# Gate row moved ahead of the first scores, the first query copied by halves, and one token tile normalised on ScalarE, in an attention and mixture-of-experts block

## The chip, the cores and the metric

The kernel is one program that runs on all 8 cores of one Trainium2 chip, with no exchange between them. Each core computes 128 of the 1024 output tokens. The metric is the device time of the slowest core, in microseconds (us). Three runs of the kernel before gave 156.57, 158.11 and 175.96 us, median 158.11 us.

## The reference, cut to what matters

```python
mod = (silu(c) @ wmod).reshape(2, 6, 1, 256)      # sa, ca, ga, sb, cb, gb: shift, scale, gate, twice
ga = (2 * (ga >= 0) - 1) * maximum(abs(ga), 0.25)  # the gate row of the attention half; gb alike
h = layernorm(x) * (1 + ca) + sa                   # x: (2, 512, 256)
q, k, v = split(h @ Wqkv.T)                        # 16 heads of 128
w = softmax(q @ k.T * 128 ** -0.5)
x = x + ga * ((w @ v) @ Wout.T)
h = layernorm(x) * (1 + cb) + sb
r = softmax(top_k(h @ gate_w, 8))                  # 64 experts, 8 for each token
x = x + gb * sum(r * ((silu(h @ gate_proj) * (h @ up_proj)) @ down_proj))
```

## The kernel before, in words

**Tiling.** A core holds the 512 tokens of its batch as four tiles of 128: tile 0 is its own (`x_own`), tiles 1 to 3 (`x_rest`) are only keys and values. The 16 heads go in four groups `g` of four heads `j`. Keys are never projected: the query is multiplied by the key weights instead (`query_key`), and the result is multiplied with the transposed normalised tokens (`keys_hi`, `keys_lo`). Products that need full precision are made in three passes of a high and a low part (`three_pass`), and so most tensors exist as a pair: ScalarE (ACT) rounds the high part, VectorE (DVE) or GpSimd (POOL) subtracts it to get the low part.

**Engines and order.** Each engine runs its own list of instructions in the order in which it is written, and the lists meet only at semaphores (`wait_ge`, `then_inc`). Nothing else orders the work. SP issues nearly all the loads, in written order, on one queue. The parts of the list that matter here are these.

- PE (TensorE), lines 1141 to 1172: four dummy products, transposes of tile 0, the shift and scale columns of the modulation (`columns` with `wmod_shift_a`, L982; `scale_column`, L971), two products of `x_own` with the identity (L1137, which starts the output bank with the residual, and L1155, whose result nobody reads), the query of group 0 (`first_query`, L1011), transposes of tiles 1 to 3 (L1160), `query_key(0)` (L1027), the query of group 1 (`query(1)`, L1001), the scores of heads 0 to 2 (`scores`, L963 to L965, six instructions for each head), `query_key(1)`, the scores of head 3, the gate row (`gate_row_part`, L987, four instructions). Then the loop over groups begins: transposes of the probabilities of a head (`transpose_probs`, L1055), then the scores of the same head of the next group.
- ACT, lines 586 to 615: the modulation columns (L587, L591), the two halves of `h_own` (L595), the copy of the query (`q_copy`, L501), the high part of the keys (L600), the high part of `query_key` (`qk_high`, L509), and the exponentials (`exponent`, L518).
- DVE, lines 794 to 826: statistics of the four tiles (L703, L708, L711), their normalisation (`normalise`, L716), the low parts of keys (L813) and of `query_key` (`qk_low`, L732), the maxima of the scores (`maximum`, L739), and, at its end, the copy of the gate row (`copy_gate`, L772). After that the loop takes the low parts of the transposed probabilities (`pt_low`, L748).
- POOL: the reciprocal roots of the variances (`layernorm_rstd`, L436), the low part of the tokens (L464), and the division of the probabilities by their row sum (`normalise`, L406).

**Waits around the change.** `query(g)` needs its weights (`wq_loaded`) and the query bank free. `query_key(g)` needs `wk_loaded` and the copied query. `scores(0, j)` needs the low part of the keys and, for head 0, each half of `qk_low(0)`. `transpose_probs(0, 0)` needs the first half of `qk_low(1)`, and `transpose_probs(0, 2)` needs `pt_low(0, 0)`, since they share a bank.

**Banks.** There are 8 banks of 512 fp32 columns. The query goes into `head_bank` (bank 6), `query_key` into the two `wide_bank` (banks 4 and 5), the scores of head j into bank j, and the gate row into bank 6.

**Loads.** SP issues, in this order: own tokens, shift columns, tiles 1 and 2, tile 3, the two halves of the first query weights, `wk(0)`, `wq(1)`, `wk(1)`, the gate columns `wmod_gate_a` (L372), the router, `wvo(0)`, and so on. Weights of a group are 512 KB for `wq` and 512 KB for `wk`, the gate columns 256 KB.

Of the kernel before, what the change touches and what calls it, by code (L numbers as in the profile page):

```python
# [7 lines left out]
ALU = mybir.AluOpType  # L8
# [43 lines left out]
def build_program():  # L52
# [17 lines left out]
    with ctx:  # L70
        def sem(name):
            return ctx.enter_context(nc.semaphore(name))
# [148 lines left out]
        rstd_done, xn_done = sem("rstd_done"), sem("xn_done")  # L221
        xt_ready = sem("xt_ready")
        xt_own_ready, h_own_done = sem("xt_own_ready"), sem("h_own_done")
        keys_hi_done, keys_lo_done, xn_hi_done, xn_lo_done = sem("keys_hi_done"), sem("keys_lo_done"), sem("xn_hi_done"), sem("xn_lo_done")
        q_ready, q_copied = sem("q_ready"), sem("q_copied")
        qk_ready, qk_hi_done, qk_lo_done = sem("qk_ready"), sem("qk_hi_done"), sem("qk_lo_done")
        s_ready, max_done, exp_done, inv_done, norm_done = sem("s_ready"), sem("max_done"), sem("exp_done"), sem("inv_done"), sem("norm_done")
# [66 lines left out]
        def _(sp):  # L294
# [200 lines left out]
        def _(act):  # L495
# [89 lines left out]

            act.wait_ge(shift_a_ready, 1)
            nc.scalar.activation(cols_a[:, 0:DC, :], column_view(shift_bank, 1), ACT.Copy).then_inc(cols_a_done, 1)  # L587
            act.wait_ge(one_ready, 1)
            for c in range(DC):
                act.wait_ge(scale_a_ready, c + 1)  # L590
                nc.scalar.activation(cols_a[:, DC + c, :], scale_bank[c][:, 0:2], ACT.Identity,  # L591
                                     bias=one_col[:, 0:1]).then_inc(cols_a_done, 1)
                act.wait_ge(xt_own_ready, c + 1)
                act.wait_ge(cols_a_done, c + 2)
# [105 lines left out]
        def _(dve):  # L700
# [114 lines left out]

            qk_low(0)
            maximum(0, 0)
            maximum(0, 1)
# [6 lines left out]
            invert(0, 3)  # L825
            copy_gate(0, gate_a_bank[:, 0:DIM])
            for g in range(HG):
# [132 lines left out]
        def _(pe):  # L960
# [5 lines left out]

            def scale_column(i):

                pe.wait_ge(wmod_scale_loaded, 16)
                for c in range(DC):  # L970
                    last = nc.tensor.matmul(scale_bank[i][:, 0:COL], wmod_scale_a[:, 0, c, i * P:(i + 1) * P], silu_c[:, c, 0:COL],  # L971
                                            start=(c == 0), stop=(c == DC - 1))
                last.then_inc(scale_a_ready, 1)

# [14 lines left out]
            def query(g):  # L989
                pe.wait_ge(wq_loaded[g % 2], 16 * (g // 2 + 1))  # L990
                if g < 3:

                    pe.wait_ge(q_copied, g)
                else:

                    pe.wait_ge(o_lo_done, g - 2)
                if g == 2:
                    pe.wait_ge(rows_copied, 1)
                for j in range(GH):
                    for c in range(DC):  # L1000
                        last = nc.tensor.matmul(head_bank[:, j * P:(j + 1) * P], wq_of(g, c, j), h_own[:, c, :],  # L1001
                                                start=(c == 0), stop=(c == DC - 1))
                last.then_inc(q_ready, 1)

            def first_query():

                for c in range(DC):
                    pe.wait_ge((wq_half_loaded, wq_loaded[0])[c], 16)
                    pe.wait_ge(h_own_done, c + 1)
                    for j in range(GH):  # L1010
                        last = nc.tensor.matmul(head_bank[:, j * P:(j + 1) * P], wq_of(0, c, j), h_own[:, c, :],  # L1011
                                                start=(c == 0 and j == 0), stop=(c == DC - 1), skip_group_check=True)
                last.then_inc(q_ready, 1)

            def query_key(g):
                pe.wait_ge(wk_loaded[g % 2], 16 * (g // 2 + 1))
                pe.wait_ge(q_copied, g + 1)
                if g == 1:
# [6 lines left out]
                for c in range(DC):  # L1025
                    for j in range(GH):
                        last = nc.tensor.matmul(wide_bank[c][:, j * P:(j + 1) * P], wk_of(g, j, c),  # L1027
                                                q_t[:, j * P:(j + 1) * P], start=True, stop=True)
                    last.then_inc(qk_ready, 1)
# [120 lines left out]
            pe.wait_ge(silu_c_done, 1)  # L1150
            columns(shift_bank, wmod_shift_a, 1, wmod_shift_loaded, shift_a_ready)
            for i in range(DC):
                scale_column(i)
            residual()
            nc.tensor.matmul(bank[4][:, 0:DIM], ident[:], x_own[:], start=True, stop=True)  # L1155
            first_query()
            for t in range(1, KT):
                pe.wait_ge(xn_done, t + 1)
                for c in range(DC):
# [44 lines left out]

            pe.wait_ge(xn_done, KT + 1)
            for c in range(DC):
# [133 lines left out]
```

## Time and profile before

| what | us |
|---|---|
| median of three runs | 158.11 |
| fastest of them | 156.57 |
| the profiled execution, its own time | 156.46 |
| its span (slowest core, core 4) | 154.9 |
| spans of the eight cores | 153.7 to 154.9 |
| PE busy | 149.3 |
| DVE, ACT, POOL busy | 103.3, 98.8, 69.6 |

The span runs from the first to the last instruction of a core. The 1.56 us between span and time lie around it. The profiled core is the slowest, core 4; the other seven cores' traces of the same execution can be read as well. PE's granted clock is full on every core.

### The profile page before, as it was taken

To read this page: it belongs to the slowest core of one execution; us is meant where nothing else is said; L and a number is where in the kernel's file an instruction comes from. 1 tells how busy PE (TensorE), PEld (TensorE's weight loads), DVE (VectorE), ACT (ScalarE), POOL (GpSimd) and SP (SyncE) were. 2 spreads that over 40 slices of the span, in tenths; PEclk is the share of its full clock that TensorE was granted. 3 is DMA by queue.
4 is the path that set the end of the run, shared out by engine and by line. 5 is a ranking of instruction groups with operands and counts; after the bars stand their busy time and mean duration, and the time that the engine had idled before them with its cause. 6 is when DMAs were issued, how large, how long until landed. Compare 5 with 4: busy or idle time off the path is not lost.

```text
span 154.9 us, 3293 instructions; the slowest of 8 cores (153.7 to 154.9 us)
## 1 busy us (share of the span) xinstructions
PE 149.3 (96%) x951; PEld 135.3 (87%) x951; DVE 103.3 (67%) x228; ACT 98.8 (64%) x175; POOL 69.6 (45%) x54
## 2 busy tenths in 40 slices
PE   6898899999999999999999999999999999999994
PEld 3586888888898889988898898999999999999993
DVE  0356255892057711567249947499999999999963
ACT  3537355669475696756778255896888987746320
POOL 2120093489999599999999300095000000000040
PEclk9999999999999999999999999999999999999999
DMA  5798999999996000399997003999999500000001
GB/s 47 220 308 283 341 318 337 320 325 344 331 339 271 4 6 0 89 352 311 242 319 281 3 2 89 279 305 325 330 336 342 244 4 0 0 0 4 0 2 34
DMA packets 8337, 29.77 MB, mean 192 GB/s; under 512 B 1024, under 2 KB 1664, under 8 KB 7808
## 3 DMA queue, kind: packets, MB, share of 16 engines
q1 hardware_dynamic: 8032, 29.30, 59.2%
q10 hardware_dynamic: 288, 0.26, 0.5%
q8 instruction: 8, 0.13, 0.3%
q14 instruction: 9, 0.07, 0.2%
HBM read 29.43 MB, written 0.13 MB: 191 GB/s over the span
## 4 chain that ended last, share of the span: by engine, by line
PE 88%; DMA 7%; SPq 2%; issue 1%; DVE 0%; DVEq 0%
PE bank L1232 7%; PE bank L1233 7%; PE bank L1241 7%; DMA wqk<-wqk 7%; PE bank L965 5%; PE bank L963 5%; PE bank L964 5%; PE bank L1075 5%; PE bank L1074 5%; PE bank L1081 5%; PE bank L1055 5%; PE bank L1097 4%; PE bank L1001 4%; PE bank L1027 3%; PE bank L1260 3%; PE bank L1261 3%
## 5 line engine op out<-in xcount | busy, mean ns | idle before, releaser
L721 DVE TENSOR_TENSOR gu_lo<-gu,we_hi 128x768 fp32r<-128x768 f32 x24 | 26.2, 1096 | 0.0
L563 ACT ACTIVATE we_hi<-gu 128x768 fp32r<-128x768 f32 x32 | 25.3, 845 | 0.0
L1232 PE MATMUL bank<-we_hi,h_hi 128*128 128x384 f32 x64 | 22.8, 356 | 0.0
L1233 PE MATMUL bank<-gu_lo,h_hi 128*128 128x384 f32 x64 | 21.6, 338 | 0.0
L492 POOL TENSOR_TENSOR down<-down,gates 128x768 f32<-128x768 f32 x1 | 1.8, 1835 | 41.3 <-DVE down_lo L726 41.3
L406 POOL TENSOR_TENSOR probs<-probs,row_inv 128x512 f32<-128x512 f32 x16 | 16.3, 1046 | 4.7 <-DVE row_inv L744 4.7
L1241 PE MATMUL bank<-we_hi,h_lo 128*128 128x384 f32 x64 | 16.4, 338 | 0.0
L906 DVE SCALAR_TENSOR_TENSOR hidden<-bank,routing,silu_g 128x96 f32<-128x96 f32 x64 | 15.6, 301 | 1.0 <-ACT silu_g L682 1.0
L518 ACT ACTIVATE probs<-bank,neg_max 128x512 f32<-128x512 f32 x16 | 11.0, 687 | 8.2 <-DVE neg_max L739 8.2
L748 DVE TENSOR_TENSOR pt_lo<-bank,pt_hi 128x512 fp32r<-128x512 f32 x16 | 10.7, 687 | 7.3 <-ACT pt_hi L526 7.2
L675 ACT ACTIVATE ht_hi<-bank 128x384 fp32r<-128x384 f32 x15 | 7.4, 493 | 12.8 <-PE bank L1252 12.7
L428 POOL TENSOR_TENSOR gu_lo<-gu,we_hi 128x768 fp32r<-128x768 f32 x8 | 14.6, 1849 | 0.0
L739 DVE TENSOR_REDUCE neg_max<-bank 128x1 f32<-128x512 f32 x16 | 11.0, 688 | 4.2 <-PE bank L965 4.2
L963 PE MATMUL bank<-keys_hi,qk_hi 128*128 128x512 f32 x32 | 13.8, 430 | 0.0
L1074 PE MATMUL bank<-pt_hi,xn_hi 128*128 128x512 f32 x32 | 12.7, 398 | 0.0
L965 PE MATMUL bank<-keys_hi,qk_lo 128*128 128x512 f32 x32 | 12.6, 394 | 0.0
L570 ACT ACTIVATE down_hi<-down 128x768 fp32r<-128x768 f32 x15 | 12.6, 845 | 0.0
L964 PE MATMUL bank<-keys_lo,qk_hi 128*128 128x512 f32 x32 | 12.5, 392 | 0.0
L1075 PE MATMUL bank<-pt_hi,xn_lo 128*128 128x512 f32 x32 | 12.5, 391 | 0.0
L526 ACT ACTIVATE pt_hi<-bank 128x512 fp32r<-128x512 f32 x16 | 9.2, 598 | 5.1 <-PE bank L1055 5.1
L1232 PEld LDWEIGHTS bank<-we_hi,h_hi 128*128 128x128 f32 x64 | 12.0, 188 | 0.4 <-issue 0.3
L1233 PEld LDWEIGHTS bank<-gu_lo,h_hi 128*128 128x128 f32 x64 | 12.1, 189 | 0.0
(147 smaller groups left out, 362.6 us busy)
## 6 DMA issues: line engine op xcount, KB each, us to landing
gu<-experts SPq DMA_DIRECT2D x16, 768.0 KB, 14.1
down<-experts SPq DMA_DIRECT2D x16, 384.0 KB, 14.7
wvo<-wvo SPq DMA_DIRECT2D x4, 1024.0 KB, 10.1
wqk<-wqk SPq DMA_DIRECT2D x7, 512.0 KB, 11.0
wmod_b<-wmod SPq DMA_DIRECT2D x1, 768.0 KB, 9.9
wqk<-wqk SPq DMA_DIRECT2D x2, 256.0 KB, 6.9
wmod_scale_a<-wmod ACTq DMA_DIRECT2D x1, 256.0 KB, 5.5
wmod_shift_a<-wmod SPq DMA_DIRECT2D x1, 256.0 KB, 5.3
```

Source lines behind the costliest of these rows:

```text
L406: nc.gpsimd.tensor_tensor(probs[g % 2][:, j, :], probs[g % 2][:, j, :], row_inv[:, col:col + 1].broadcast_to([P, SEQ]), ALU.mult).then_inc ...
L563: nc.scalar.activation(we_hi[n % EARLY][:, part, :], gu[n % PLACES][:, part, :], ACT.Copy).then_inc(we_hi_done[part], 1)
L721: nc.vector.tensor_tensor(gu_lo[n % PLACES][:, part, :], gu[n % PLACES][:, part, :], we_hi[n % EARLY][:, part, :].bitcast(F32), ALU.subtra ...
L906: nc.vector.scalar_tensor_tensor(out=hidden[n % 2][:, part], in0=up_bank[n % 2][:, part], scalar=routing[:, ex:ex + 1], in1=silu_g[n % 2][ ...
L963: nc.tensor.matmul(dst, hi, moving_hi, start=start, stop=False)
L964: nc.tensor.matmul(dst, hi, moving_lo, start=False, stop=False)
L965: return nc.tensor.matmul(dst, lo, moving_hi, start=False, stop=stop)
L1074: nc.tensor.matmul(wide_bank[c][:], xn_hi[:, k, d], hi, start=(k == 0), stop=False)
L1075: nc.tensor.matmul(wide_bank[c][:], xn_lo[:, k, d], hi, start=False, stop=False)
L1232: nc.tensor.matmul(bank_cols, h2_hi[:, c, :], we_hi[n % EARLY][:, part, cols], start=(c == 0), stop=False)
L1233: nc.tensor.matmul(bank_cols, h2_hi[:, c, :], gu_lo[n % PLACES][:, part, cols], start=False, stop=False)
L1241: last = nc.tensor.matmul(bank_cols, h2_lo[:, c, :], we_hi[n % EARLY][:, part, cols], start=False, stop=(c == DC - 1))
```

## The change

The diff has five parts.

- **Loads.** The gate columns are loaded before `wq(1)` instead of behind `wk(1)`.
- **Columns by halves in turn.** PE makes shift half 0, scale half 0, shift half 1, scale half 1 (`column`), and ACT copies each as it comes, so that the first half of `h_own` needs only the first two. The product L1155 is taken out.
- **First query in halves.** Heads 0 and 1 go to bank 6, heads 2 and 3 to bank 5; ACT copies each pair by itself, and `query_key(0)` waits for the second pair only ahead of its head 2.
- **Tile 1 on ScalarE.** DVE makes one new small operation, `mean_rstd`, which is minus the mean times the reciprocal root for tile 1, and ACT normalises tile 1 with scale and bias. DVE normalises tiles 2 and 3 as before.
- **Order on PE.** Behind `query_key(0)` come now the gate row, the scores of heads 0 and 1, `query(1)`, the scores of head 2, `query_key(1)`, the scores of head 3. The gate row goes to bank 3, so head 3's scores wait for its copy. On DVE the gate row is copied between `qk_low(0)` and the first maximum; on ACT the high part of the tokens comes before the exponentials, and the copy of the second query after the second exponential.

```diff
+        mean_rstd = sb(ctx, "mean_rstd", [P, 1])
-        shift_bank, scale_bank, gate_a_bank = wide_bank[1], (head_bank, bank[3]), head_bank
+        shift_bank, scale_bank, gate_a_bank = (wide_bank[1], bank[2]), (head_bank, bank[3]), bank[3]
+        first_query_bank = (head_bank, wide_bank[1])
...
             load_wk(0)
+            sp.dma_start(wmod_gate_a[:].rearrange("p c d -> p (c d)"), wmod_in[GATE_A]).then_inc(wmod_gate_loaded, 16)
             load_wqk(1)
-            sp.dma_start(wmod_gate_a[:].rearrange("p c d -> p (c d)"), wmod_in[GATE_A]).then_inc(wmod_gate_loaded, 16)
...
-            act.wait_ge(shift_a_ready, 1)
-            nc.scalar.activation(cols_a[:, 0:DC, :], column_view(shift_bank, 1), ACT.Copy).then_inc(cols_a_done, 1)
             act.wait_ge(one_ready, 1)
             for c in range(DC):
+                act.wait_ge(shift_a_ready, c + 1)
+                nc.scalar.activation(cols_a[:, c, :], shift_bank[c][:, 0:2], ACT.Copy).then_inc(cols_a_done, 1)
                 act.wait_ge(scale_a_ready, c + 1)
...
-            q_copy(0)
+            act.wait_ge(mean_rstd_done, 1)
+            nc.scalar.activation(xn[:, 1, :], x_rest[:, 0, :], ACT.Identity, scale=rstd[:, 1:2],
+                                 bias=mean_rstd[:, 0:1]).then_inc(xn_act_done, 1)
+            act.wait_ge(q_half_ready, 1)
+            nc.scalar.activation(q_t[:, 0:2 * P], first_query_bank[0][:, 0:2 * P], ACT.Copy, scale=SCALE).then_inc(q_half_copied, 1)
+            act.wait_ge(q_ready, 1)
+            nc.scalar.activation(q_t[:, 2 * P:4 * P], first_query_bank[1][:, 0:2 * P], ACT.Copy, scale=SCALE).then_inc(q_copied, 1)
...
             qk_high(0)
+            act.wait_ge(xn_act_done, 1)
+            act.wait_ge(xn_done, KT - 1)
+            nc.scalar.activation(xn_hi[:], xn[:], ACT.Copy).then_inc(xn_hi_done, 1)
+            exponent(0, 0)
+            exponent(0, 1)
             q_copy(1)
-            act.wait_ge(xn_done, KT)
-            nc.scalar.activation(xn_hi[:], xn[:], ACT.Copy).then_inc(xn_hi_done, 1)
-            for j in range(3):
-                exponent(0, j)
+            exponent(0, 2)
             qk_high(1)
             exponent(0, 3)
...
-            normalise(1, KT - 1, 2, rest, own_norm)
+            dve.wait_ge(rstd_done, 2)
+            nc.vector.tensor_scalar(mean_rstd[:], mean_var[:, 1, 0:1], rstd[:, 1:2], -1.0, ALU.mult, ALU.mult).then_inc(mean_rstd_done, 1)
+            normalise(2, KT - 1, 2, rest, own_norm)
             normalise(KT - 1, KT, 3, rest, own_norm)
...
             qk_low(0)
+            copy_gate(0, gate_a_bank[:, 0:DIM])
             maximum(0, 0)
...
-            copy_gate(0, gate_a_bank[:, 0:DIM])
...
             query_key(0)
-            query(1)
-            for j in range(3):
-                scores(0, j)
-            query_key(1)
-            scores(0, 3)
             pe.wait_ge(wmod_gate_loaded, 16)
             for c in range(DC):
                 last = gate_row_part(gate_a_bank, wmod_gate_a[:], c)
             last.then_inc(rows_ready, 1)
+            scores(0, 0)
+            scores(0, 1)
+            query(1)
+            scores(0, 2)
+            query_key(1)
+            pe.wait_ge(rows_copied, 1)
+            scores(0, 3)
```

## Rows read from the trace of the kernel before

**Rows 1.** The page: PE busy tenths and GB/s by fortieths of the span

```profile
PE   6898899999999999999999999999999999999994
GB/s 47 220 308 283 341 318 337 320 325 344 331 339 271 4 6 0 89 352 311 242 319 281 3 2 89 279 305 325 330 336 342 244 4 0 0 0 4 0 2 34
```

**Rows 2.** Chain that ended last, core 4, first 36 us: start us, us, what

```profile
4.65 10.99 DMA wqk<-wqk
15.88 2.02 PE bank L1001 x16
...
17.91 0.23 PE bank L963
...
22.02 1.78 PE bank L1027 x16
...
25.19 0.86 PE bank L987 x4
26.05 0.44 PE bank L1055 x4
...
29.71 0.44 PE bank L1055 x4
```

**Rows 3.** Spans and clocks of cores 6 and 7

```profile
core 6: 154.3 us, clock 1.000
core 7: 154.5 us, clock 1.000
```

**Rows 4.** Waits of PE on core 4: us in total, times, longest

```profile
PE bank L1001 <- DMA wqk<-wqk: 1.0, 1, 1.0
PE bank L1149 <- DVE xn L716: 0.4, 1, 0.4
```

**Rows 5.** Timeline of core 7, PE and DVE: start us, us, engine, line

```profile
10.33 0.59 PE L1155 MATMUL bank<-x_own,ident 128*128 128x256 f32 x2
10.76 1.95 PE L1011 MATMUL bank<-h_own,wqk 128*128 128x128 f32 x16
13.54 2.02 PE L1027 MATMUL bank<-q_t,wqk 128*128 128x128 f32 x16
15.40 1.84 PE L1001 MATMUL bank<-h_own,wqk 128*128 128x128 f32 x15
...
11.60 1.31 DVE L716 TENSOR_SCALAR xn<-x_rest,mean_var,rstd 128x256 f32<-128x256 f32 x3
...
15.56 1.64 DVE L732 SCALAR_TENSOR_TENSOR qk_lo<-bank,cols_a,qk_hi 128x512 fp32r<-128x512 f32 x2
```

**Rows 6.** Timeline of core 4 around the query, the keys and the first probabilities

```profile
8.90 0.46 ACT L595 ACTIVATE h_own<-bank,cols_a 128x128 f32<-128x128 f32 x1
...
10.97 0.15 DVE L711 TENSOR_SCALAR var_eps<-mean_var 128x1 f32<-128x1 f32 x1
...
11.27 0.69 POOL L436 TENSOR_TENSOR rstd<-var_eps,minus_half 128x1 f32<-128x1 f32 x1 [0.20 <-DVE var_eps L711]
...
12.04 0.60 ACT L501 ACTIVATE q_t<-bank 128x512 f32<-128x512 f32 x1 [1.97 <-PE bank L1011]
...
14.93 1.59 DVE L732 SCALAR_TENSOR_TENSOR qk_lo<-bank,cols_a,qk_hi 128x512 fp32r<-128x512 f32 x2
...
14.98 0.69 ACT L509 ACTIVATE qk_hi<-bank,cols_a 128x512 fp32r<-128x512 f32 x1 [0.20 <-PE bank L1027]
...
28.16 0.69 DVE L748 TENSOR_TENSOR pt_lo<-bank,pt_hi 128x512 fp32r<-128x512 f32 x1
```

**Rows 7.** The chain on core 7: the first transposes of probabilities

```profile
25.51 0.44 PE bank L1055 x4
```

**Rows 8.** The load of the gate columns: KB each, us to landing; its issue

```profile
wmod_gate_a<-wmod SPq DMA_DIRECT2D x1, 256.0 KB, 11.7
...
5.93 0.48 SPq L372 DMA_DIRECT2D wmod_gate_a<-wmod  x1
```

**Rows 9.** Landing of `wk(0)`, issued on core 4 at 3.87 us

```profile
DMA to landing us min/median/max: 8.4/8.4/8.4
```

More of the change, by code:

```diff
@@ L221, in build_program @@
         rstd_done, xn_done = sem("rstd_done"), sem("xn_done")
-        xt_ready = sem("xt_ready")
+        xt_ready, mean_rstd_done, xn_act_done = sem("xt_ready"), sem("mean_rstd_done"), sem("xn_act_done")
         xt_own_ready, h_own_done = sem("xt_own_ready"), sem("h_own_done")
@@ L225, in build_program @@
         q_ready, q_copied = sem("q_ready"), sem("q_copied")
+        q_half_ready, q_half_copied = sem("q_half_ready"), sem("q_half_copied")
         qk_ready, qk_hi_done, qk_lo_done = sem("qk_ready"), sem("qk_hi_done"), sem("qk_lo_done")
@@ L593, in _ @@
                 act.wait_ge(xt_own_ready, c + 1)
-                act.wait_ge(cols_a_done, c + 2)
+                act.wait_ge(cols_a_done, 2 * (c + 1))
                 nc.scalar.activation(h_own[:, c, :], bank[c][:, 0:P], ACT.Identity, scale=cols_a[:, DC + c, 0:1],
                                      bias=cols_a[:, c, 0:1]).then_inc(h_own_done, 1)
-            q_copy(0)
+            act.wait_ge(mean_rstd_done, 1)
[5 more added lines that the diff above has]
+            nc.scalar.activation(q_t[:, 2 * P:4 * P], first_query_bank[1][:, 0:2 * P], ACT.Copy, scale=SCALE).then_inc(q_copied, 1)
             for c in range(DC):
@@ L965, in three_pass, with column @@
                 return nc.tensor.matmul(dst, lo, moving_hi, start=False, stop=stop)
-            def scale_column(i):
-                pe.wait_ge(wmod_scale_loaded, 16)
+            def column(i, banks, w, loaded, ready):
+                pe.wait_ge(loaded, 16)
                 for c in range(DC):
-                    last = nc.tensor.matmul(scale_bank[i][:, 0:COL], wmod_scale_a[:, 0, c, i * P:(i + 1) * P], silu_c[:, c, 0:COL],
+                    last = nc.tensor.matmul(banks[i][:, 0:COL], w[:, 0, c, i * P:(i + 1) * P], silu_c[:, c, 0:COL],
                                             start=(c == 0), stop=(c == DC - 1))
-                last.then_inc(scale_a_ready, 1)
+                last.then_inc(ready, 1)
             def columns(dst, w, mods, loaded, ready):
@@ L996, in query @@
                     pe.wait_ge(o_lo_done, g - 2)
-                if g == 2:
-                    pe.wait_ge(rows_copied, 1)
                 for j in range(GH):
@@ L1010, in first_query @@
                     for j in range(GH):
-                        last = nc.tensor.matmul(head_bank[:, j * P:(j + 1) * P], wq_of(0, c, j), h_own[:, c, :],
-                                                start=(c == 0 and j == 0), stop=(c == DC - 1), skip_group_check=True)
+                        last = nc.tensor.matmul(first_query_bank[j // 2][:, j % 2 * P:(j % 2 + 1) * P], wq_of(0, c, j), h_own[:, c, :],
+                                                start=(c == 0 and j % 2 == 0), stop=(c == DC - 1), skip_group_check=True)
+                        if c == DC - 1 and j == 1:
+                            last.then_inc(q_half_ready, 1)
                 last.then_inc(q_ready, 1)
@@ L1016, in query_key @@
                 pe.wait_ge(wk_loaded[g % 2], 16 * (g // 2 + 1))
-                pe.wait_ge(q_copied, g + 1)
+                if g == 0:
+                    pe.wait_ge(q_half_copied, 1)
+                else:
+                    pe.wait_ge(q_copied, g + 1)
                 if g == 1:
@@ L1026, in query_key @@
                     for j in range(GH):
+                        if g == 0 and c == 0 and j == 2:
+                            pe.wait_ge(q_copied, 1)
                         last = nc.tensor.matmul(wide_bank[c][:, j * P:(j + 1) * P], wk_of(g, j, c),
@@ L1150, in _ @@
             pe.wait_ge(silu_c_done, 1)
-            columns(shift_bank, wmod_shift_a, 1, wmod_shift_loaded, shift_a_ready)
             for i in range(DC):
-                scale_column(i)
+                column(i, shift_bank, wmod_shift_a, wmod_shift_loaded, shift_a_ready)
+                column(i, scale_bank, wmod_scale_a, wmod_scale_loaded, scale_a_ready)
             residual()
-            nc.tensor.matmul(bank[4][:, 0:DIM], ident[:], x_own[:], start=True, stop=True)
             first_query()
             for t in range(1, KT):
-                pe.wait_ge(xn_done, t + 1)
+                if t == 1:
+                    pe.wait_ge(xn_act_done, 1)
+                else:
+                    pe.wait_ge(xn_done, t)
                 for c in range(DC):
@@ L1202, in _ @@
             gate_row_part(gate_b_bank, wmod_b[:, 2], 0)
-            pe.wait_ge(xn_done, KT + 1)
+            pe.wait_ge(xn_done, KT)
             for c in range(DC):
```

## The prediction

> **What bounds the kernel now.** I read the page's busy shares first, then the chain of waits, then PE's own waits, then the cores side by side. PE is busy 149.3 of 154.9 us by the table above, and its row of tenths shows no hole behind the first slices [rows 1]. So a change can help only by closing a hole of PE or by taking work off it. Past the dummy products, PE's only waits with a releaser on core 4 are 0.4 us for the first normalised tile and 1.0 us ahead of `query(1)`, for the load of `wq(1)` [rows 4]. The chain says the same: the load of `wq(1)` lands at 4.65 + 10.99 = 15.64 us, `query(1)` starts at 15.88, and from there to the loop PE follows PE [rows 2]. From the first transposes of probabilities on, at 26.05 us on core 4, all of PE's work is in an order that the change leaves alone. So I take that start, call it T, as the one number that the change moves, and the end of the span moves with it, if no other engine comes late.
>
> But the hole is core 4's. On core 7, second slowest at 154.5 us [rows 3], `query(1)` starts at 15.40, right behind `query_key(0)` (13.54 + 1.78, a group's 16 products taking 1.78 us in the chain [rows 2, 5]). That core has no DMA hole there, and its T is 25.51 us [rows 7]. The time is that of the slowest core, so what counts is what the change gives core 7 once core 4 has stepped back.
>
> **The change part by part.**
>
> *Order on PE.* Pieces of work by the chain [rows 2]: the scores of one head (22.02 - 17.91) / 3 = 1.37 us, a query or a `query_key` 1.78, the gate row 0.86. The sum is the same in both orders. What differs is the work that stands behind `query_key(0)` and what it needs. Before: `query(1)`, which needs `wq(1)`. After: the gate row (0.86), then scores that need both halves of `qk_low(0)`. Then T = end of the second half of `qk_low(0)` + 0.1 (semaphore; an estimate: POOL's 11.27 stands 0.15 behind DVE's 10.97 + 0.15 [rows 6]) + 0.7 (the second half of head 0's scores) + 3 x 1.37 + 2 x 1.78 = that end + 8.47. With upstream work unmoved: core 4, 14.93 + 1.59 + 8.47 = 24.99 against 26.05, a gain of 1.06; core 7, 15.56 + 1.64 + 8.47 = 25.67 against 25.51, a loss of 0.16 [rows 2, 5, 6, 7]. So by itself the reorder trades a load wait of some cores for a short DVE wait of all.
>
> *L1155 taken out.* Two instructions, 10.76 - 10.33 = 0.43 us of PE on the path on core 7 [rows 5], since the query followed at once. On core 4 it hid in a wait, worth 0 there.
>
> *Columns in turn.* Same eight and eight products; one more small copy on ACT, which sits idle there; the first `h_own` half comes up to 0.45 us earlier, but PE reaches the query no earlier than its own list allows. I count 0.
>
> *Query in halves.* `q_copy` took 0.60 us, 12.04 to 12.64 on core 4 [rows 6]; ahead of `query_key(0)` there is thus a semaphore's time at least. Two copies of 256 columns cost ACT perhaps 0.4 each, the first beside PE's last four products, so the wait for the copy goes: 0.1 to 0.3 us.
>
> *Tile 1 on ScalarE.* DVE loses one of three operations (1.31 / 3 = 0.44 [rows 5]) and gains `mean_rstd`, about 0.15, like the other operation of one column [rows 6]. ACT gains one operation of 256 columns, bounded by 0.46 (128 columns, same form) and 0.69 (512 columns) [rows 6], and I take 0.57, between them. It stands on ACT's list ahead of the query copy. On core 4 it would run from about 11.4 to 12.0, and the first query half is ready four products before the whole (12.04 less 4 x 0.11, 11.6), so it delays that copy by 0.4 us; the copies would end near 12.65, where the one copy ended before. The tile-3 transposes are not helped: they wait for POOL's third root, 11.27 + 0.69 = 11.96 [rows 6], and then for DVE's last normalisation, as before. So on core 4 this part gives about 0, and on core 7, where statistics came late as well, the transposes end at about 13.25 instead of 13.46. `query_key(0)` then starts 0.25 us earlier on core 7, and the high part of the keys, no longer behind the whole copy, lets `qk_low(0)` end about 0.45 earlier (0 to 0.5 are the bounds).
> The rows have 0.44 us for a tile on DVE [rows 5] and at least 0.46 on ACT [rows 6]. "ScalarE: Activation LUTs" of the Trainium skill, in its rules for kernel authors, says to use VectorE for additions and multiplications; by its fit (186 ns, 93 for each pointer operand, 0.833 for each column) the ACT operation would be an estimated 0.59 us. By it the sum is the same, since DVE's share is not what ends last.
>
> *Gate load ahead.* 256 KB before `wq(1)` at 283 GB/s [rows 1] is 0.9 us. `wq(1)` comes to 16.5 on core 4 and is wanted at about 18.7; `wk(1)` behind it is wanted above 21. So these waits are covered by 2 us. SP issues one DMA of 0.48 us [rows 8] earlier; the queue is backed up by 11 us, so issue costs nothing. SP's later wait for `query(1)`, ahead of `wq(3)`, comes 2 us later than now, with as deep a backlog. The gate columns themselves landed at 5.93 + 11.7 = 17.6 [rows 8]; now they land between `wk(0)`, 3.87 + 8.4 = 12.3 [rows 9], and the old landing of `wq(1)`, 15.64. PE wants them at 14.7. I take half of that gap, 13.9, and 0 for the wait. Bounds: 0 and 15.88 - 14.7 = 1.2 us, of which 1.1 (the scores would have waited for DVE until 15.8 anyway, with 0.86 of gate row ahead) less that cover, so 0.9.
>
> *What is late next.* T moves ahead of the ACT and DVE work that hangs on head 3 and `query_key(1)`, since the 0.86 of gate row between them is gone. `transpose_probs(0, 2)` began at 29.71, and `pt_low(0, 0)` that it needs ended at 28.16 + 0.69 = 28.85: slack 0.86 [rows 2, 6], which is now 0.0. I charge 0.1, bounds 0 and 0.4. The gate copy (0.42) leaves DVE's list just there and goes where DVE waits for scores, worth 0.
>
> **The sum.** Core 7: -0.16 + 0.45 = 0.29 less 0.1 late next, 0.2 to 0.3 gained, 154.5 to 154.25. Core 4: 1.06 + 0.05 - 0.1 = 1.0, 154.9 to 153.9. Core 6, like 7 with a late start: 154.3 to 154.0. Slowest after: 154.25, a gain of 0.65 us. Against the profiled execution's 156.46 that gives **155.8 us**. The shown runs of before stand higher, 156.57 and 158.11, median 158.11; the same gain on these would be 155.9 and 157.5.
>
> **The rivals.**
>
> *A. Core 4's gain is real and the others' is not.* `qk_low(0)` is not earlier, or the probabilities' low part costs 0.4. For it: the transposes hang on POOL's root. Against: on core 7 PE itself was ahead of the query by 0.43 of dead work. Slowest: core 7 at 154.5 + 0.16 = 154.7, time 156.2; with the 0.4, 156.5.
>
> *B. Slower: the gate row takes over the wait.* PE's list now has the gate row ahead of every score. If the 256 KB land behind schedule, all scores stand. It decides from the landing at which T is what it was: 26.05 - 9.04 (4 x 1.37 + 2 x 1.78) - 0.86 - 0.25 = 15.9 us on core 4, and 25.51 - 9.04 - 1.11 = 15.4 on core 7. Each microsecond beyond costs one. Landing at 16.6, about its old place less 1 us, gives 156.46 + 0.7 = 157.2. For it: `wq(1)` of core 4 needed 3.4 us behind `wk(0)` for 512 KB, double the rate's 1.8. Against: even that pace puts 256 KB at 14.0.
> "DMA: Bandwidth & Descriptors" of the Trainium skill, in the section on why a DMA increments its semaphore by 16, says that a transfer runs on up to 16 engines that finish independently and counts as landed when the last has. By that rule one laggard engine holds the gate row too, and this rival gets its chance; the 3.4 us agree with it.
>
> *C. More than forecast.* Every core takes 0.5 to 0.6 from upstream, and the slowest core of most executions is one with the load hole, as in this one. That would be 1.3 us gained: 155.1.
>
> **How the numbers follow.** Forecast (gain 0.3 to 1.0) 0.58, A 0.2, B 0.1, C 0.12. The range: C and a little below at 154.9; above, A and B reach 157.2, and one of the shown undisturbed runs of before lay 1.6 us above the profiled one, so I go to 158.0. Two per cent, 3.1 us, is about what a measurement of this kernel can tell from no change. No case faster reaches it, 0.02 for what I don't see; slower by 3.1 needs a landing near 19 us, or a stall in the loop: 0.03. Within: 0.95.
>
> **What would show it.** `query(1)` starts near 18.5 us with no DMA wait; scores of head 0 start near 15.7 and wait a few tenths for DVE `qk_lo` between halves; the gate row runs right behind `query_key(0)`, and its load lands by 14.7; T falls to 24.9 to 25.3 on all cores, and the spread between cores shrinks from 1.2 us (153.7 to 154.9); ACT's operation on tile 1 takes 0.5 to 0.6. `transpose_probs(0, 2)` shows at most 0.1 of wait. Wrong would be: PE waiting for the gate load, a DMA wait at `query(1)` or `query_key(1)`, or a T that is earlier with an end that is not.

## The result: 1% slower, and the profile after

| | before | after |
|---|---|---|
| median of 20 runs each, same chip, us | 156.43 | 157.64 |
| ratio, 95% interval | | 1.010 [1.008, 1.012] |
| profiled execution, its own time | 156.46 | 157.18 |
| its slowest core's span | 154.9 | 155.6 |

Some executions of either kernel are slower, with a lower granted clock on some cores; the two medians include them, while the ratio and the mean cores below leave them out. The medians lie 1.2 us apart, and the ratio makes it about 1.6 us.

The forecast was 155.8, 0.65 us below the profiled execution of before, so the direction was wrong. That the range of 154.9 to 158.0 holds 157.64 is luck: its upper end was drawn for a late gate load and for the spread between runs of before, and neither is what happened. By the bound of 2% the kernel is not told from before; by its interval it is slower.

In both kernels the fastest and the slowest core lie 1.1 to 1.2 us apart, but all of them moved up ([rows 3] have 154.3 and 154.5 for cores 6 and 7). After, the answer on the cores' spans says:

```profile
core 3: 154.5 us, clock 1.000
...
core 5: 155.6 us, clock 1.000
```

The page of after shows PE as full as before [rows 1], with the first slices denser and the first loads sooner:

```profile
PE   6799998999999999999999999999999999999994
GB/s 69 205 335 312 304 347 314 327 331 318 336 370 199 0 6 0 160 248 285 285 341 271 0 2 183 253 298 287 325 343 340 208 4 0 0 0 0 4 2 34
```

PE's waits on core 5, the slowest after (us in total, times, longest):

```profile
PE bank L1161 <- DVE h_own L802: 1.5, 1, 1.5
PE bank L984 <- DMA wmod_shift_a<-wmod: 0.6, 1, 0.6
PE bank L1073 <- DVE qk_lo L743: 0.4, 1, 0.4
PE bank L1167 <- DVE xn L727: 0.3, 1, 0.3
PE bank L1147 <- DVE o_lo L778: 0.2, 1, 0.2
```

Set beside [rows 4], the wait for `wq(1)` is gone. Two stand in its place that before did not have: 0.4 us at L1073, the transposes of probabilities, for the low part of `query_key(1)`, and 0.2 us at L1147, the last output product of the last group.

The chain that ended last, core 5 (start us, us, what), answers to [rows 2]:

```profile
13.19 1.79 PE bank L1045 x16
14.98 0.87 PE bank L1000 x4
15.97 0.47 PE bank L976
...
16.91 0.33 PE bank L976
...
17.70 0.23 PE bank L976
...
19.09 1.78 PE bank L1012 x16
...
22.25 1.80 PE bank L1045 x16
24.13 0.69 ACT qk_hi L512
24.92 0.76 DVE qk_lo L743
25.81 0.63 PE bank L1073 x4
...
87.50 0.95 PE bank L1143 x8
88.44 0.08 issue
88.52 0.71 PE bank L1147 x4
...
91.36 0.40 ACT o_hi L559
91.76 0.03 issue
91.78 0.02 DVEq L776
91.81 0.40 issue
92.21 0.44 DVE o_lo L778
92.64 0.14 issue
92.78 0.47 PE bank L1147 x2
```

Read it in three places. (1) `query_key(0)`, gate row and first scores run in the new order, as planned. (2) Between `query_key(1)` and the first transposes the chain leaves PE and goes through ACT and DVE. (3) At 91.81 stand 0.40 us of "issue" ahead of the second half of `o_lo`: DVE had passed its wait at 91.78, nothing was missing, and still it did not start.

For the tables below I took from the traces of all eight cores the start of certain products and averaged them: end of the second half of `qk_low(0)`; T, the first product of the first transposes; the stretch of heads, from the fourth transposes to the start of the last value products; from these to the first expert product; from there to the end. T by this reading is not always the chain's: in before, where the transposes run right behind the gate row, it lies 0.16 us ahead of the chain's (25.35 against 25.51 on core 7 [rows 7]); in after, where they waited, both are the same (25.81 on core 5).

| kernel | qk_low(0) ends | T behind it | T to 4th transposes | heads | values to experts | experts | end |
|---|---|---|---|---|---|---|---|
| before | 16.72 | 8.43 | 5.48 | 57.57 | 6.80 | 59.22 | 154.21 |
| after | 16.30 | 9.18 | 5.60 | 57.78 | 7.16 | 59.20 | 155.22 |

Everything up to `qk_low(0)` came 0.42 us earlier, as forecast. Then 0.75 is lost before T, 0.12 from there to the fourth transposes, 0.21 in the heads, 0.36 ahead of the experts. Before's 8.43 still has the hole of the query load in it, on cores 4 and 5 (9.37 and 9.23); its other six cores stand at 8.12 to 8.15, and beside them after loses 1.04 before T. So there were at least two things to explain: a T that is late, and losses behind T, where the order had not been touched.

### The profile page after: what moved, and what is told of

It reads as the page before. It is cut to its first block, busy times and chain, and to the rows that moved or that the text cites. A ratio compares the mean times of both kernels' runs of the same rounds, so it can differ in the third digit from the quotient of the medians.

```text
span 155.6 us, 3299 instructions; the slowest of 8 cores (154.5 to 155.6 us)
## 1 busy us (share of the span) xinstructions
PE 149.8 (96%) x949; PEld 134.6 (87%) x949; DVE 103.5 (66%) x228; ACT 99.4 (64%) x178; POOL 69.7 (45%) x54
## 4 chain that ended last, share of the span: by engine, by line
PE 91%; DMA 4%; issue 1%; DVE 1%; ACT 1%; SPq 0%; DVEq 0%; ACTq 0%
PE bank L1254 7%; PE bank L1263 7%; PE bank L1255 7%; PE bank L1093 5%; PE bank L1092 5%; PE bank L1073 5%; PE bank L976 5%; PE bank L1099 5%; PE bank L1045 5%; PE bank L978 4%; PE bank L977 4%; DMA wmod_shift_a<-wmod 4%; PE bank L1115 4%; PE bank L1012 3%; PE bank L1282 3%; PE bank L1287 3%
## 5 line engine op out<-in xcount | busy, mean ns | idle before, releaser
L919 DVE SCALAR_TENSOR_TENSOR hidden<-bank,routing,silu_g 128x96 f32<-128x96 f32 x64 | 15.7, 308 | 1.0 <-ACT silu_g L693 1.0
L976 PE MATMUL bank<-keys_hi,qk_hi 128*128 128x512 f32 x32 | 13.9, 435 | 0.1
```

The lines of the kernel that those rows point to most:

```text
L919: nc.vector.scalar_tensor_tensor(out=hidden[n % 2][:, part], in0=up_bank[n % 2][:, part], scalar=routing[:, ex:ex + 1], in1=silu_g[n % 2][ ...
L976: nc.tensor.matmul(dst, hi, moving_hi, start=start, stop=False)
```

## The experiments

**The theory.** In each trace I numbered the rows of ACT's and DVE's instruction lists from 0, waits and the seven rows ahead of the program's own counted as rows. On all eight cores alike rows 59 and 187, 128 apart, come late: elsewhere an instruction of an idle engine starts 0.06 to 0.07 us behind the wait ahead of it. In after it is 0.37 and 0.34 at ACT's rows 59 and 187, and 0.47 and 0.42 at DVE's; of the 0.47 only 0.23 is idle time, since the operation ahead still ran. In the kernel before these rows did no harm: on DVE both are waits; on ACT row 59 is the exponential (0,3), as late, but not wanted at once, and row 187 a weight conversion that runs close behind another, where nothing of it is seen. The change adds seven rows to ACT's list and one to DVE's, and other instructions come to stand there:

| row | before | after |
|---|---|---|
| ACT 59 | exponential (0,3) | exponential (0,2), ahead of `qk_high(1)` |
| ACT 187 | `down_hi` | exponential (3,3) |
| DVE 59 | a wait | second half of `qk_low(1)` |
| DVE 187 | a wait | second half of the last `o_lo` |

Theory F: the late rows cause the losses behind T and some of the one before it. Rival R: the new order causes them all. A wait that is already satisfied moves all later rows by one and needs nothing else, so F can be tested without touching the work. In later runs theory O says what the new order costs by itself.

"Mean core" is the average of the eight cores' spans over a kernel's runs, less the same for before in the same comparison (24 to 34 runs of before, 6 to 12 of the kernel), with one standard error behind ±; it is finer than the ratio of times, which goes by the slowest core. The stages come from one profiled execution of each kernel.

**e1, e2, e3, e4: shift the rows.**

e1 is the changed kernel with three waits more:

```diff
             nc.scalar.activation(probe[:, 1:2], cond[:, 0:1], ACT.Exp)
+            act.wait_ge(zeros_ready, 1)
+            act.wait_ge(cond_loaded, 16)
...
             normalise(0, 1, 1, own, own_norm)
+            dve.wait_ge(half_ready, 1)
```

The other three are the kernel before: e2 with that one wait on DVE, e3 with two there (`half_ready`, `ident_zeroed`), e4 with seven on ACT in the first place.

> The changed kernel with two waits more on ScalarE and one more on VectorE, all early, where the engine idles, and for semaphores that are long up. No work is added. Theory F (late issue at a fixed place of an engine's list): in both traces, on all 8 cores alike, row 59 and row 187 of ScalarE's and VectorE's lists start 0.35 to 0.45 us late, 128 rows apart, as 8 KB instruction transfers run beside; the change has moved these places onto operations that others wait for (the exponential of head 2 and of group 3's head 3 on ScalarE, the second half of qk_low(1) and the second half of the last o_low on VectorE). The added waits push the places onto rows that wait anyway. Then T comes 0.3 to 0.5 us earlier, the stretch from the last value products to the experts goes back from 7.16 to 6.8, and the time falls by 0.8 to 1.1 us from 157.6, to 156.5 to 156.8 (ratio to before 1.000 to 1.004). Theory R (the loss is the order itself: less slack between qk_high, exponentials and the transposes): nothing moves, 157.6, ratio 1.010.

> The kernel before with one satisfied wait more on VectorE, early. Theory F: row 187 of VectorE's list is now the second half of the last o_low, so that alone starts 0.35 to 0.4 us late on all cores, and the time rises by 0.3 to 0.45 us, ratio 1.002 to 1.003; nothing else moves. Theory R: no change, 1.000 within 0.001, since a wait of 0.06 us in an idle stretch costs nothing.

> The control of the one before: two satisfied waits more on VectorE instead of one. Theory F: row 187 is now the wait ahead of the second half of the last o_low, where the engine waits anyway, so the cost is gone again: ratio 1.000. A theory in which any added wait costs would have twice the loss of the one-wait kernel.

> The kernel before with seven satisfied waits more on ScalarE, early, as many rows as the change adds. Theory F: row 187 is now the exponential of group 3's head 3, 0.33 us late on all cores; POOL's divisions, which hang on it, and so its later subtractions end 0.3 later, and VectorE's low(4), which takes 5.33 us for two operations beside POOL, ends 0.3 later with them: PE waits about 0.2 us for o_low, ratio 1.001 to 1.002. Row 59 is the exponential of head 2, where the old order has 0.9 us of slack: no loss. Theory R: ratio 1.000.

| kernel | ratio, interval | mean core | T behind | 4th | heads | to experts |
|---|---|---|---|---|---|---|
| e1 | 1.0026 [1.0010, 1.0042] | +0.40 ± 0.05 | 8.87 | 5.51 | 57.55 | 6.80 |
| e2 | 1.0036 [1.0022, 1.0051] | +0.41 ± 0.06 | 8.12 | 5.48 | 57.54 | 7.16 |
| e3 | 1.0028 [1.0006, 1.0049] | +0.10 ± 0.04 | 8.22 | 5.48 | 57.57 | 6.80 |
| e4 | 1.0015 [0.9996, 1.0035] | +0.30 ± 0.06 | 8.34 | 5.48 | 57.78 | 6.80 |

e2 is the plainest. One wait that was already satisfied, put some 80 us ahead of the place where it tells, lengthens the stretch from values to experts from 6.80 to 7.16, the very number of after. A second one (e3) takes it back to 6.80. e3's time was not as quiet as F asked for, 1.0028 [1.0006, 1.0049] where 1.000 was expected; its stages are those of before, and its mean core is 0.10 higher. Where that comes from is open; the other theory of its expectation, that each wait costs by itself, would have made it twice e2's 0.41. In the column of T, e3's 8.22 and e4's 8.34 contain the hole of the query load (on one core and on three); their other cores stand at 8.12 to 8.15. e4 gives the heads 57.78, after's number, with before's order. And three waits take about three quarters of the loss off the changed kernel (e1). Rival R falls.

The place on DVE of core 5, first in before and then in e2 (start us, us, engine, line, and in brackets idle time before and its releaser):

```profile
89.72 0.42 DVE L767 TENSOR_TENSOR o_lo<-bank,o_hi 128x256 fp32r<-128x256 f32 x1 [0.99 <-ACT o_hi L556]
90.61 0.43 DVE L767 TENSOR_TENSOR o_lo<-bank,o_hi 128x256 fp32r<-128x256 f32 x1 [0.47 <-ACT o_hi L556]
```

```profile
90.41 0.42 DVE L767 TENSOR_TENSOR o_lo<-bank,o_hi 128x256 fp32r<-128x256 f32 x1 [0.99 <-ACT o_hi L556]
91.67 0.42 DVE L767 TENSOR_TENSOR o_lo<-bank,o_hi 128x256 fp32r<-128x256 f32 x1 [0.84 <-ACT o_hi L556]
```

DVE idles as long as before ahead of the first half, and 0.37 us longer ahead of the second.

The late row 59, also on DVE of core 5, in the changed kernel:

```profile
24.92 0.75 DVE L743 SCALAR_TENSOR_TENSOR qk_lo<-bank,cols_a,qk_hi 128x512 fp32r<-128x512 f32 x1 [1.80 <-ACT qk_hi L512]
25.90 0.75 DVE L743 SCALAR_TENSOR_TENSOR qk_lo<-bank,cols_a,qk_hi 128x512 fp32r<-128x512 f32 x1 [0.23 <-issue]
```

and in e1, where the two halves run on without a gap and print as one group of two:

```profile
24.75 1.41 DVE L745 SCALAR_TENSOR_TENSOR qk_lo<-bank,cols_a,qk_hi 128x512 fp32r<-128x512 f32 x2 [1.48 <-ACT qk_hi L512]
```

**e5 and e9: one engine at a time.** The changed kernel with e1's wait on DVE alone (e5), with its two waits on ACT alone (e9).

> The changed kernel with one wait more on VectorE (already satisfied), none on ScalarE. Theory F (every 128th row of an engine's instruction list issues 0.3 to 0.5 us late, here rows 59 and 187): VectorE's row 187 is a wait again, so the stretch from the last value product to the experts is back from 7.16 to 6.80 us; ScalarE's rows 59 and 187 are still the exponentials (0,2) and (3,3), so the first transpose of probabilities still comes 9.2 us behind the end of qk_low(0), and the stretch of heads still takes 57.7 to 57.8; ratio to the kernel before 1.007 to 1.009 (the change as it is: 1.010). Rival R (the VectorE wait changes nothing): 1.010.

> The changed kernel with two waits more on ScalarE (already satisfied), none on VectorE. Theory F: ScalarE's late rows 59 and 187 are the copy of the second query and a wait, so the first transpose of probabilities comes 8.8 to 8.95 us behind qk_low(0) in place of 9.2, and the stretch of heads takes 57.5 to 57.6; VectorE's row 187 is still the low part of o, so values to experts stays at 7.16. Ratio to the kernel before 1.0045 to 1.0065. Rival R: 1.010, stretches unchanged.

| kernel | ratio, interval | mean core | T behind | 4th | heads | to experts |
|---|---|---|---|---|---|---|
| e5 | 1.0087 [1.0053, 1.0120] | +0.88 ± 0.08 | 9.24 | 5.51 | 57.78 | 6.80 |
| e9 | 1.0057 [1.0039, 1.0075] | +0.82 ± 0.07 | 8.86 | 5.59 | 57.57 | 7.16 |

Each stage goes by its own engine's rows, as expected. ACT's row 59 costs 0.35 at T, ACT's row 187 costs 0.2 in the heads, DVE's row 59 0.1 between the first and the fourth transposes, DVE's row 187 0.36 ahead of the experts. Together that is 1.0 us. e9's chain on core 5 still has DVE's late row, at the same instruction as after:

```profile
86.88 0.95 PE bank L1145 x8
87.83 0.63 PE bank L1149 x4
...
91.00 0.02 DVEq L778
91.02 0.40 issue
91.42 0.43 DVE o_lo L780
```

but its output products (L1149, L1147 in after), which stand ahead of the last value products, follow without the 0.08 of "issue" and the slower 0.71 that after has at 88.44. That is where the 0.2 of the heads shows on PE. The way there can be followed on core 5 of e5 and e1, which differ in ACT's two waits alone. Counted from the fourth transposes, in e5 the exponential (3,3) is 0.27 us later, POOL's division that needs it 0.22, POOL's work on the weights behind it 0.22 to 0.24, DVE's `gu_lo` beside it takes 2.52 us in place of 2.29, and the `o_lo` that the output products wait for comes 0.23 later.

**e8: the new order alone.** The kernel before, with the gate load, the gate row, its copy, `query(1)` and its copy where the change puts them, and no other part of it. Its late rows fall where they do in before: on DVE on two waits, on ACT on the exponential (0,3) and `down_hi`.

```diff
             query_key(0)
-            query(1)
-            for j in range(3):
-                scores(0, j)
-            query_key(1)
-            scores(0, 3)
             pe.wait_ge(wmod_gate_loaded, 16)
...
+            scores(0, 0)
+            scores(0, 1)
+            query(1)
+            scores(0, 2)
+            query_key(1)
+            pe.wait_ge(rows_copied, 1)
+            scores(0, 3)
```

> The kernel before with the new order alone: gate row and its load, its copy and query(1), q_copy(1) moved as in the change, nothing else. Its rows 59 and 187 fall on the same harmless instructions as before, so no wait is added. Theory O: first transpose of probabilities 8.8 to 9.0 us behind qk_low(0), on all eight cores alike, so mean end 154.5 to 154.9 and ratio 1.002 to 1.005. The prediction's rule (0.16 us earlier where the first scores had no load to wait for): 0.998 to 1.000.

Ratio 1.0040 [1.0024, 1.0056], mean core +0.75 ± 0.05, T 8.85 us behind `qk_low(0)`. In before the six cores without a load hole stand at 8.14. So the order costs 0.7 us wherever there is no hole; that is theory O, and the prediction's rule, a loss of 0.16 (the expectation above has its sign the other way round), is off by half a microsecond. From T to the fourth transposes e8 takes 5.58 us, 0.10 more than before. ACT's row 59, the exponential (0,3), stands in that stretch, so row 59 may not be quite harmless in the new order; no run separates the two.

**e6: the rest of the change alone.** Columns and query in halves, tile 1 on ACT, L1155 out, all in before's order, with the three waits of e1. The part of its edit that sets PE's order back, against the changed kernel:

```diff
             query_key(0)
+            query(1)
+            for j in range(3):
+                scores(0, j)
+            query_key(1)
+            scores(0, 3)
             pe.wait_ge(wmod_gate_loaded, 16)
...
-            scores(0, 0)
-            scores(0, 1)
-            query(1)
-            scores(0, 2)
-            query_key(1)
-            pe.wait_ge(rows_copied, 1)
-            scores(0, 3)
```

> The early parts of the change alone (columns by halves, query copied in halves, tile 1 normalised on ScalarE, no own transpose of the residual), with the gate row, its load, query(1) and q_copy(1) in the order of the kernel before, and with two satisfied waits on ScalarE and one on VectorE so that rows 59 and 187 harm nothing. Theory O (what is left of the loss is the new order around the first scores): first transpose of probabilities 8.1 to 8.4 us behind qk_low(0), which ends 0.3 to 0.5 us earlier than in the kernel before; end 153.5 to 153.9 on the mean core, ratio 0.995 to 0.998. Rival L (the loss lies in the early parts, such as tile 1 on ScalarE): 8.7 to 8.9 us behind qk_low(0) and a ratio of 1.002 to 1.004.

Ratio 0.9985 [0.9960, 1.0010], mean core -0.28 ± 0.07; T 8.15 behind a `qk_low(0)` that ends at 16.18. O again, L falls. This is the best kernel of the study: its mean core is ahead of before's, its time is not told from before's. Its chain on core 5:

```profile
12.37 2.02 PE bank L1049 x16
14.39 1.79 PE bank L1016 x16
16.18 0.23 PE bank L978
...
20.30 1.78 PE bank L1049 x16
...
23.47 0.86 PE bank L1002 x4
24.33 0.44 PE bank L1077 x4
```

`query(1)` (L1016) runs from 14.39 to 16.18, exactly while ACT and DVE make the two halves of the first `query_key`; the scores follow at 16.18 with no wait. In the changed kernel the gate row stands in that place (14.98 to 15.85 in the chain of after) and `query(1)` stands at 19.09, on the path.

**e10: e6 without the three waits.** A forward test of F: by count alone the late rows had to fall on the exponentials (0,2) and (3,3) and on the last `o_lo`.

> The early parts alone in the old order, as in e6, but without the three satisfied waits. By count, ScalarE's row 59 is then the exponential (0,2) and row 187 the exponential (3,3), VectorE's row 59 the maximum (0,3) and row 187 the second low part of o. Theory F: the gate row stands ahead of the first transposes and covers the first two, so these still come 8.1 to 8.3 us behind qk_low(0); the stretch of heads grows to 57.75 to 57.8 and values to experts to 7.16; 0.5 to 0.6 us more than e6, ratio 1.001 to 1.003. Rival R (the waits did nothing, the order was all): as e6, 0.9985, with stretches of 57.56 and 6.80.

Ratio 1.0030 [1.0011, 1.0050], mean core +0.22 ± 0.06, half a microsecond behind e6; T 8.19, heads 57.75, values to experts 7.16. Each stage as F had it. T did not suffer although the exponential (0,2) was late, since the gate row ahead of the transposes hid it: that row was the slack. The same place on core 4:

```profile
90.38 0.02 DVEq L775
90.40 0.41 issue
90.81 0.44 DVE o_lo L777
```

**e7: take the exponential out of the way.** e1 with `qk_high(1)` ahead of the exponential (0,2) on ACT.

```diff
             q_copy(1)
-            exponent(0, 2)
             qk_high(1)
+            exponent(0, 2)
```

> The changed kernel with the three satisfied waits, and with ScalarE's qk_high(1) ahead of the exponential (0,2) in place of behind it. Theory O: in the new order scores(0,2) come behind query(1), so the exponential (0,2) holds up qk_high(1), and through qk_low(1) the first transposes; with the two exchanged the first transpose comes about 8.4 to 8.6 us behind qk_low(0) in place of 8.87, ratio 0.999 to 1.001. Rival P (TensorE's own work sets it, the exponential does not): 8.8 to 8.9 us, ratio 1.002 to 1.004.

Ratio 1.0016 [0.9993, 1.0039], mean core +0.24 ± 0.05. T 8.80 behind `qk_low(0)`, where e1 had 8.87 and I expected 8.4 to 8.6. My half of the theory fell: with its rows in place the exponential holds up the transposes by 0.07 us and no more, and PE's own list sets T. Its chain, core 5, has no other engine between the scores and the transposes:

```profile
16.36 0.32 PE bank L979
...
18.54 1.78 PE bank L1015 x16
...
21.72 1.94 PE bank L1048 x16
...
25.05 0.44 PE bank L1076 x4
```

**e11 and e12: two of the early parts by themselves.** e11 is e6 with tile 1 normalised on DVE again (waits keep the rows in place). e12 is the kernel before without L1155, which moves no row of ACT or DVE.

```diff
             residual()
-            nc.tensor.matmul(bank[4][:, 0:DIM], ident[:], x_own[:], start=True, stop=True)
             first_query()
```

> The early parts in the old order as in e6, but with tile 1 normalised on VectorE again (rows kept where they were by satisfied waits). Prediction's step: nothing on cores where the third root comes late, 0.2 to 0.45 us later on others, so qk_low(0) ends 0 to 0.3 later than in e6 on the mean core and the ratio is 0.998 to 1.001. Rival S (the operation on ScalarE holds up the copy of the query and costs more than it frees): qk_low(0) earlier than in e6, ratio 0.996 to 0.998.

> The kernel before without the own product of the residual (bank 4, read by nobody), nothing else; no row of ScalarE or VectorE moves. Prediction's step: 0.43 us of TensorE on cores whose first query has no load to wait for, 0 on the others: mean core 0.2 to 0.43 us earlier, ratio 0.997 to 0.999. Rival H (it is hidden behind the tiles' normalisation, which sets query_key(0)): 0.999 to 1.001.

| kernel | ratio, interval | mean core |
|---|---|---|
| e11 | 0.9991 [0.9973, 1.0010] | -0.21 ± 0.06 |
| e12 | 0.9990 [0.9963, 1.0018] | -0.10 ± 0.07 |

Tile 1 on ACT is worth 0.07 ± 0.09 (-0.28 against -0.21): nothing that these runs can tell. In the two profiled executions `qk_low(0)` ends at 16.46 in e11 and 16.18 in e6, but that time varies by 0.3 between executions of kernels with the same early parts. L1155 is worth 0.10 ± 0.07, not 0.43, nearer to rival H than to the prediction's step. Without it the query of e12 starts 0.12 us behind the end of the product ahead of it on five cores, released by ACT's `h_own`, and on the other three it waits about 0.6 us for its weights. So on the cores without a load wait about half of the product's 0.43 was covered by ACT's work. The rest of e6's 0.28, about 0.1, falls to the halves of columns and query; these runs don't separate it from nothing.

## Right and wrong, step by step

**Upstream of `qk_low(0)`: within its bounds, the parts mis-shared.** Forecast 0.45 us earlier (bounds 0 to 0.5), measured 0.42 between the profiled executions; e6 against before over many runs says 0.28. A large part of the forecast's gain was to come from the copies and from tile 1 on ACT, and of that the runs show little. L1155 was put at 0.43, since the query followed it at once; on core 0, with no load to wait for, the first query starts 2.73 us behind the first shift product in before, 2.51 in e12 and 2.23 in after. So the product was worth 0.22 there, and the columns in turn, which I counted at 0, another 0.28. On the mean core load waits hide part of both: the earlier PE comes, the more often it seems to meet a load. In the eight kernels with the new early parts `query_key(0)` waits for `wk(0)` on 5 of 64 cores (0.4 to 1.1 us), in the six with the old ones on 1 of 48. ACT's operation on tile 1 was taken at 0.57 and took 0.60. The fit in "ScalarE: Activation LUTs" of the Trainium skill, section "What ACT_TABLE_LOAD costs", had given an estimated 0.59; the trace agrees.

**Gate load: right, and with it rival B out.** On core 5 it landed 8.6 us behind its issue at 4.32, so at 12.9, and on the eight cores at 12.2 to 13.7, where I had 13.9 and needed 14.7. PE has no wait for it on any core. The scores of head 0 started at 15.63 on the mean core, forecast 15.7.

**"Then T = end of the second half of `qk_low(0)` + ... = that end + 8.47": the step that failed first.** On after's core 5 `qk_low(0)` ended at 16.62 and the chain puts T at 25.81, so 9.19 behind it, 0.72 more than the sum. Term by term from the chain: 0.29 to the product that needs it, not 0.1; 0.80 for the rest of head 0's scores, not 0.7; three scores at 1.38 to 1.39, not 1.37; `query(1)` and `query_key(1)` 1.78 and 1.80. That is 8.83, 0.36 over. A further 0.37 is the wait for DVE's `qk_lo`, with the late exponential ahead of it; the sum had no term for it. What I set the sum against was off too. On core 7 [rows 5, 7] before's T came out only 0.16 earlier than the formula, and I took the reorder for nearly neutral; but 25.51 is the chain's time, and the first product of these transposes started at 25.35, so the loss by my own sum was 0.32, and with the terms as measured it is 0.7. What I did not look at is in [rows 5]: PE has a hole of one fixed length behind `query_key(0)`, while ACT and DVE split its result, and before filled it with `query(1)`, 1.78 us, to the tenth (15.40 to 17.2, where `qk_lo` ends). The change fills it with 0.87 of gate row and puts 1.78 on the path instead of 0.87. That is 0.9 lost. The scores start 0.65 us ahead of the end of `qk_low(0)` in place of 0.1, which gives 0.55 back, and those of head 0 then take 1.73 us (15.97 to 17.70) in place of 1.38, which takes 0.35 of it again: 0.7 in all, and 0.7 is what e8 measured.

**"The end of the span moves with it, if no other engine comes late": the second.** Another did, in places that the change had not touched. From T to the end after lost 0.7 us (0.12, 0.21 and 0.36), and e1 gets all but 0.03 of it back with three idle waits. I compared operations and transfers and never the positions in an engine's list.

**"What is late next": the lost slack was right, its price was looked for in the wrong place.** I named the 0.86 of gate row between `query_key(1)` and the transposes as slack that would go, and charged 0.1, bounds 0 to 0.4. Its loss made ACT's row 59 visible: in e10 the same exponential is as late and T does not feel it, in after it costs 0.35. I had looked for it at the transposes of head 2, where from T to the fourth transposes only 0.12 was lost, and not at T itself.

**Core 4's gain.** It was real (no core after waits for `wq(1)` ahead of `query(1)`), but worth less than I made of it. Cores 4 and 5 of the profiled execution of before had the hole. Over the 83 runs of before that came with the experiments the mean core's span was 153.8 us, where the profiled one has 154.2. So the execution that I read was above the usual, and a part of the forecast's gain was a repair of that one execution. How often the hole comes can be said only roughly: in the profiled executions of before, e2, e3, e4 and e12, which load in the same order, PE stands idle ahead of `query(1)` on 2, 0, 1, 3 and 0 of the eight cores.

**The other rivals.** A doubted the gain of the other cores, which was right, and put the time at 156.2 to 156.5, still too low; C, a larger gain, did not happen. No rival held a loss behind T.

Of the ledger, the 1.04 ahead of T is 0.7 for the order and 0.35 for ACT's row 59. On the mean core it reads: early parts -0.28 (e6), order +0.75 (e8), sum +0.47; e1 measures +0.40. The late rows add 1.0 by the stages, and after's own runs have a mean core of 155.34, 1.5 above before's 153.8. The pieces come within 0.1 of the whole, though after and e1 were timed in different comparisons.

## What to carry to other kernels

When PE waits for another engine for a fixed time, look at what fills that hole and how long it is: a filler that fits to the tenth must not be exchanged for a shorter one, since the difference lands on the path, whatever the sum of the work. And before a small loss is put down to the change's logic, number the rows of ACT's and DVE's lists in both kernels: adding one wait can move a late instruction onto the path tens of microseconds away, and adding another can take it off again. A comparison of two orders is clean only when the same rows are harmless in both.

## What the runs showed of the hardware

On ACT and DVE rows 59 and 187 of the instruction list come 0.28 to 0.36 us late (0.34 to 0.43 behind a wait, in place of 0.06 to 0.07), on all cores and in every one of these kernels where the row can be seen, whatever instruction stands there. Idle time ahead of the row does not make it good: in after ACT idled 1.83 us ahead of its row 59 and was late all the same. It is hidden where the row is a wait that comes early, or where the instruction ahead of it still runs. DVE's row 443, again 256 on, shows it once more: in before, e4 and e12 it is a wait that comes 0.42 us behind the wait ahead of it, while in after the same two waits stand at rows 443 and 444 and are 0.07 us apart. Row 315 of DVE settles nothing, since in all kernels the engine was still at work there. The page of after lists the queues that bring instructions (packets, MB, share):

```profile
q8 instruction: 8, 0.13, 0.3%
q14 instruction: 9, 0.07, 0.1%
```

Nine packets and 0.07 MB are 8 KB each, and the trace gives 8192 bytes for every one of them. That the late rows have to do with bringing in the next block of instructions is likely from this and from their distance of 128, and not shown: the packets of core 5 start at 27.8 and 30.3 us behind rows at 23.45 and 25.90, but at 93.1 behind one at 92.21, and no run here could act on them. "Runtime: NRT & Kernel Launch" of the Trainium skill, in its section on instruction fetch, says that an engine drives its own queue to bring the next block of 16 KiB (256 instructions), and that crossing into it costs one bump of that queue, mostly hidden. A cost that waiting ahead does not cover would agree with a bump. The measurements differ in two points: the cost is not hidden where the row stands on the path, 0.36 us in e2, and the distance here is 128 rows and the packets 8192 bytes.
